# AdaLN block on eight cores: order and grain of the last GEMM's second and third quadrants

### What does this kernel compute?

```python
x = L0_attn_x                                   # [16, 4096, 1024] float32
mod = (_silu(L0_c) @ L0_wmod).reshape(16, 6, 1, -1)
sa, ca, ga, sb, cb, gb = (mod[:, i] for i in range(6))
ga = (2 * (ga >= 0) - 1) * jnp.maximum(jnp.abs(ga), 0.25)   # gb likewise
h = _layernorm(x) * (1 + ca) + sa
x = x + ga * attn(h)    # h @ w_in.T + b_in; state = sigmoid(a)*state + b*h_t along t; @ w_out.T + b_out
h = _layernorm(x) * (1 + cb) + sb
x = x + gb * jnp.tanh(h @ weight @ aux_weight1 @ aux_weight2 + bias)
```

### Which lines change?

In the last GEMM ScalarE does the gate of the second quadrant (`scale(n, 1)`) before it evicts the third. The third quadrant's four pieces are each evicted with tanh and gated right behind it (`c21_last`). GpSimd adds the third quadrant to the output in two DMAs of two pieces each (`add_last`) instead of one. All other GEMMs are as they were.

```diff
 # sync_program, the waits at the end
-                sy.wait_ge(s_oac[q], 16 * (NCH - (1 if q == G3_PLACE[3] else 0)))
+                sy.wait_ge(s_oac[q], 16 * (NCH + {G3_PLACE[3]: -1, G3_PLACE[2]: 1}.get(q, 0)))
 # pool_program
+            def add_last(h):
+
+                gp.wait_ge(s_scl, 4 * NCH - 2 + 2 * h + 2)
+                gp.wait_ge(s_sto[RES_Q[2]], 16 * NCH)
+                gp.dma_start(out=out_h[NCH - 1, RES_Q[2], :, 2 * h:2 * h + 2],
+                             in_=XA[:, G3_PLACE[2], 2 * h:2 * h + 2],
+                             accum_op=ALU.add).then_inc(s_oac[G3_PLACE[2]], 16)
...
-                        for i in range(3 if n == NG - 1 else 4):
+                        for i in range(2 if n == NG - 1 else 4):
                             add_out(n, i)
+                        if n == NG - 1:
+                            add_last(0)
+                            add_last(1)
 # scalar_program
+            def c21_last():
+
+                X = XA[:, G3_PLACE[2]]
+                for m in range(4):
+                    sc.wait_ge(s_mm, mm_cnt(NG - 1, 5, m))
+                    sc.activation(X[:, m], Z[m][:], AF.Tanh, scale=1.0,
+                                  bias=res_scale(NG - 1, 2, m)[1]).then_inc(s_c21, 1)
+                    sc.wait_ge(s_c21, 4 * NG - 4 + m + 1)
+                    sc.activation(X[:, m], X[:, m], AF.Identity,
+                                  scale=MOD[:, 44 + m, 0:1]).then_inc(s_scl, 1)
...
                 if t == 3:
                     scale(n, 0)
                     tanh(n, EV12)
-                c21(n)
+                if n + 1 < NG:
+                    c21(n)
+                else:
+                    scale(n, 1)
+                    c21_last()
...
-                if t == 3:
+                if t == 3 and n + 1 < NG:
                     scale(n, 1)
...
-            scale(NG - 1, 2)
             tanh_last()
```

### Where does the old version spend its time?

How to read it: one execution, slowest core, us unless ns; L and a number is a source line. 1 busy time by engine, 2 the same in 40 slices (tenths; PEclk the granted TensorE clock), 3 DMA queues, 4 the chain that set the end, 5 groups by cost and what they waited for, 6 DMA issues and landing times.

```text
span 2033.1 us, 27745 instructions; the slowest of 8 cores (2023.2 to 2033.1 us)
## 1 busy us (share of the span) xinstructions
PE 1970.3 (97%) x9952; PEld 905.9 (45%) x9952; DVE 1523.3 (75%) x1127; ACT 1218.0 (60%) x1468; POOL 90.5 (4%) x135
## 2 busy tenths in 40 slices
PE   5888989999999999999999999999999999999997
PEld 2434444444444444444444444444444444444443
DVE  3557836789768884889588967988588958888862
ACT  5536455445875476656865677557754676435483
POOL 0000010000000000000000000000000000000000
PEclk9999999999999999999999999999999999999999
DMA  9998963776588647865687648864885569626575
GB/s 305 315 297 312 320 174 135 239 227 228 166 207 241 206 187 172 231 226 207 165 227 225 227 152 209 246 234 160 192 224 215 202 184 223 210 104 191 203 161 150
DMA packets 64997, 432.00 MB, mean 212 GB/s; under 512 B 8672, under 2 KB 8896, under 8 KB 15584
## 3 DMA queue, kind: packets, MB, share of 16 engines
q1 hardware_dynamic: 46224, 330.47, 48.4%
q0 software_dynamic: 17296, 97.64, 21.3%
q10 hardware_dynamic: 1344, 2.11, 0.4%
HBM read 340.94 MB, written 89.26 MB: 212 GB/s over the span
## 4 chain that ended last, share of the span: by engine, by line
PE 90%; DMA 5%; DVE 1%; ACT 1%; issue 1%; SPq 0%; ACTq 0%; DVEq 0%; POOLq 0%
PE z L552 16%; PE z L554 16%; PE z L557 16%; PE w L552 13%; PE w L554 13%; PE w L557 13%; DMA XA<-x 1%; DMA SQ<-xt 1%; DMA SV<-wt 1%; DMA SV<-a1t 1%; DMA TT<-wmod 1%; DMA ws_d<-SS 1%; PE z L574 0%; PE w L615 0%; PE w L574 0%
## 5 line engine op out<-in xcount | busy, mean ns | idle before, releaser
L552 PE MATMUL z<-OR,WR 128*128 128x512 bf16 x1664 | 632.6, 380 | 17.7 <-DVE OR L685 17.0
L554 PE MATMUL z<-OR,WR 128*128 128x512 bf16 x1664 | 632.2, 380 | 0.0
L552 PE MATMUL w<-OR,WR 128*128 128x512 bf16 x1280 | 489.6, 383 | 3.2 <-DVE WR L679 3.2
L554 PE MATMUL w<-OR,WR 128*128 128x512 bf16 x1280 | 489.4, 382 | 0.0
L557 PE MATMUL z<-OR,WR 128*128 128x512 bf16 x1664 | 427.1, 379 | 0.0
L557 PE MATMUL w<-OR,WR 128*128 128x512 bf16 x1280 | 329.1, 380 | 0.0
L552 PEld LDWEIGHTS z<-OR,WR 128*128 128x128 bf16 x1664 | 163.1, 98 | 218.1 <-issue 26.4
L557 PEld LDWEIGHTS z<-OR,WR 128*128 128x128 bf16 x1664 | 162.9, 98 | 196.7 <-issue 0.7
L554 PEld LDWEIGHTS z<-OR,WR 128*128 128x128 bf16 x1664 | 163.1, 98 | 193.3 <-issue 1.4
L719 DVE TENSOR_TENSOR OR<-YB,OR 128x2048 bf16<-128x2048 f32 x48 | 110.0, 2291 | 123.5 <-ACT OR L1160 123.5
L552 PEld LDWEIGHTS w<-OR,WR 128*128 128x128 bf16 x1280 | 126.0, 98 | 159.2 <-issue 13.5
(11 more groups left out here) (170 smaller groups left out, 2031.1 us busy)
## 6 DMA issues: line engine op xcount, KB each, us to landing
WR<-ws_d SPq DMA_DIRECT2D x168, 1024.0 KB, 6.9
XA<-x SPq DMA_DIRECT2D x32, 1024.0 KB, 15.9
SQ<-xt SPq DMA_DIRECT2D x28, 1024.0 KB, 7.6
out<-XC SPq DMA_DIRECT2D x28, 1024.0 KB, 12.0
out<-XC POOLq DMA_DIRECT2D x28, 1024.0 KB, 14.8
XC<-x POOLq DMA_DIRECT2D x21, 1024.0 KB, 11.2
SS<-mr_d POOLq DMA_DIRECT2D x14, 1024.0 KB, 6.8
XR<-wmod POOLq DMA_DIRECT2D x27, 512.0 KB, 10.4
```

The costliest lines, as they stand in the source:

```text
L552: te.matmul(ps[:], WR[:, wslot, 0, kk, c], OR[:, oslot, 0, kk, :], start=(first and kk == 0), stop=False, skip_group_check=True)
L554: te.matmul(ps[:], WR[:, wslot, 0, kk, c], OR[:, oslot, 1, kk, :], start=False, stop=False, skip_group_check=True)
```

### How long did it take before?

| | us |
|---|---|
| time, median of 3 runs | 2034.5 |
| the three runs | 2044.66, 2032.82, 2034.50 |
| span of the profiled execution (slowest core, core 5) | 2033.1 |
| spans of the 8 cores | 2023.2 to 2033.1 |
| PE busy | 1970.3 (97%) |
| DVE busy | 1523.3 (75%) |
| ACT busy | 1218.0 (60%) |
| chain that ended last | PE 90%; DMA 5%; DVE 1%; ACT 1%; issue 1% |

### What did the forecast say?

TensorE bounds the kernel until 2020.6 us, then a fixed fourth-quadrant chain ends in the last store. Only that store's landing shortens, 8.1 - 3 = 5 us, so 2034.5 - 5 = 2029.5 us, range 2026 to 2034.5 us.

### Faster or slower?

Change in run time: -0.25%.

| | before | after |
|---|---|---|
| median time, us | 2034.03 (2032.81 to 2044.66, 9 runs) | 2028.72 (2026.24 to 2038.71, 9 runs) |
| ratio to before | | 0.9975, 95% interval 0.9963 to 0.9987 |
| span of the profiled execution, slowest core, us | 2033.1 (core 5) | 2025.8 (core 2) |
| time of the profiled execution, us | not given singly | 2027.56 |
| end of the last matmul: that core; mean of 8 cores, us | 2020.62; 2017.4 | 2020.90; 2017.8 |

The kernel is 5.3 us faster by the medians, 0.25%. By the interval of the ratio the gain lies between 2.6 and 7.5 us. The last two rows say where it comes from: the last matmul ends about where it did, and what changed is the tail behind it.

The account below looks back on a forecast made before the run.

Parts of the forecast that it names:

- TensorE sets the time until its last group: Whole span up to 2020.6 us: TensorE bounds it, and its last group needs VectorE's second-quadrant eviction, not the reordered ScalarE work.
- The last store's issue stays, its landing shortens from 8.1 to about 3 us: Fourth quadrant's final 256 KB store: issue still ends at 2023.46 us, landing takes 3 us instead of 8.1 us.
- All adds would have landed by 2021.5 us: Accumulating queue: second quadrant's add out near 2005.5 us, third's halves near 2008.5 and 2012.3, all landed by about 2021.5 us.
- 8.1 - 3 = 5 us less: End of kernel: the last store's shorter landing is the whole gain, 2034.5 - 5 = 2029.5 us.
- The third quadrant's pieces and halves: Third quadrant in the last GEMM: pieces each evicted and gated in about 1.4 us, halves out near 2008.5 and 2012.3 us.
- The strongest way to the other side: Rival: third's smaller halves and piecewise waits drag, last half collides with final stores; time stays 2034.5 or rises to 2037 us.

### Why the prediction came out right, and which step of it failed

**The main cause.** The kernel is 5.3 us (0.25%) faster because the last accumulating DMAs into the output start earlier. Before, the last 1 MB add was issued 4.1 us ahead of the last matmul's end and 2.5 us behind another. It took 12.8 us to land, held up the final stores, and held GpSimd in its closing drain (its last instruction but for the meeting of the engines) until 3.5 us after it had landed. With the change the last add is issued 8.2 us ahead of the last matmul's end and lands after 8.2 us. The time from the last matmul to the end fell from 12.7 to 5.2 us in the mean of eight cores. With the same code but the adds held to about their old starting times (the last one 3.1 us ahead of the last matmul's end), the ratio to the kernel before was 1.0003 (0.9993 to 1.0012).

**TensorE sets the time until its last group, and the change doesn't touch that: held.** The last matmul of the slowest core ended at 2020.62 us before and at 2020.90 us after, in the mean of eight cores at 2017.4 and 2017.8 us.

**The last store's issue stays, its landing shortens from 8.1 to about 3 us: held, with the size a little off.** Its issue ended at 2023.46 us before and at 2023.75 us after, and it landed after 2.1 us, not 3. The Trainium skill, "DMA: Bandwidth & Descriptors", section "SWDGE vs HWDGE vs iDMA", says that within a DMA engine the software and the hardware queues are served in turn. The trace agrees that they share, though it does not show the turns: the 256 KB stores, in a hardware queue, took 7.6 to 11.1 us beside the 1 MB adds, in the software queue, and the last two took 2.1 us with no add in flight.

**All adds would have landed by 2021.5 us, ahead of the last two stores: held.** The last half of the third quadrant was issued at 2012.74 us (forecast 2012.3) and landed 8.2 us later, at 2020.9 us.

**The sum took the last store for the end of the kernel: this step failed.** "8.1 - 3 = 5 us less" rests on the store being last before and after; GpSimd's drain stood in the sum at nothing. Before, the store was not last. SyncE had seen every landing at 2031.3 us, and the program ended at 2033.1 us, after GpSimd's drain. The store path alone gave 2031.3 - 2025.6 = 5.7 us (the times at which SyncE was through), and the drain, which had ended 1.5 us behind it and no longer ended last, gave 1.5 us more. Together they are, but for 0.1 us, the 7.3 us between the two profiled spans. The drain was to be seen in the profile of before, on the closing line, as a GpSimd instruction of 16.31 us. With the adds of the changed kernel early, but 32 KB of one held back to the end, every core waited 3.4 us on GpSimd after the last landing, so this is a price of the closing drain and not of the bytes.

**Why the forecast of 2029.5 us was yet close: in part by luck.** It had 5 us for the store and nothing for the drain, where the profiled spans differ by 7.3 us. The medians differ by 5.3 us, with an interval from 2.6 to 7.5 us, so they can't tell 5 from 7.3. One part of the distance is that the profiled execution after, at 2027.56 us, is 1.2 us below its median. With the second quadrant's gate early and nothing else changed, run on another chip, the ratio of 0.9965 is a gain of 7.1 us, and the mean span of the cores fell by 7.2 us. That the 5.3 us lie at the low side of the noise is a reading; no run shows it.

**The third quadrant's pieces and halves were counted among what gets the adds out early: not needed for the gain.** With the second quadrant's gate ahead and the third gated and added whole, the kernel took 2028.93 us, ratio 0.9965 (0.9953 to 0.9977): all of the gain. With the third gated in pieces and added in halves, and the second's gate and add behind them, the ratio was 0.9993 (0.9983 to 1.0002), though the mean span of the cores was 2.4 us shorter. In the profiles the pieces and halves shorten the mean tail from 6.2 to 5.2 us when put on top of the early gate; the times don't tell the two kernels apart.

**The strongest way to the other side, that small halves drag and the last one collides with the stores:** it didn't happen. The first of the four stores met the last half and took 4.2 us; the last two took 2.1 us.

### What carries over to other kernels?

At the end of a program, list for each engine when its last instruction ends, the closing drain among them, and not only the chain of compute and the last store. In this kernel an accumulating DMA that GpSimd issues kept the kernel from ending until some 3.5 us after it had landed, so the last of these should land at least that much ahead of the last store. Of several transfers that wait on one engine, start the one whose data is ready first. What a last add costs goes by how much is still in flight ahead of it: in the slowest cores 1 MB took 9.0 us when issued 8.3 us behind another 1 MB, 9.5 us when 2.5 us behind 512 KB, and 12.8 us when 2.5 us behind 1 MB; in the mean of eight cores the last two took 11.1 and 13.0 us.

### What did the runs show of the hardware?

- GpSimd's drain at the end of the block waits for its accumulating DMAs and then some: it ended 3.52 to 3.60 us after the last one had landed in all 48 core profiles (eight cores of six kernels), whether that was 1 MB, 512 KB or 32 KB. With a 32 KB add at the end it held SyncE for 3.4 us in eight cores of eight. The drains of TensorE (4.1 us), ScalarE (0.64 us) and VectorE (0.77 us) had ended before the last DMA landed.
- The rest after the landing grew with the number of DMAs that GpSimd issued in the program: 3.52 us with 131 of them (the kernel before, and that with only the second quadrant's gate early), 3.56 us with 132 (the three kernels that add the third quadrant in two halves), 3.60 us with 133 (the one that adds the last 32 KB by a DMA of their own). The eight cores of a kernel agree within 3 ns. What makes it grow, and what it is in a program with few such DMAs, no run here shows.
- The profile's GpSimd row of such a DMA lasts 0.84 us, while the 1 MB transfers of the kernel before landed 8.2 to 19.1 us after their issue (slowest core). The Trainium skill, "Perfetto Trace Analysis", section "DMA Instruction — SWDGE (GPSIMD)", says that the end shown is that of descriptor generation and not of the data's movement; the trace agrees in that the rows end long before the landings.
- The waits view puts SyncE's closing wait down to TensorE's sequencer in every run, with 0.2 to 3.4 us in the slowest core. Where it was 1.5 us or more, it was the drain of GpSimd that ended last.
